# First projection: products in two PSUM homes, read there by squares and scaling, with ScalarE emptying both banks

### What does this kernel compute?

```python
x = x + L0_attention(x)      # cosine; the changed projection
x = x + L1_experts(x)
x = x + L2_attention(x)      # plain
x = x + L3_attention(x)      # cosine, own rows of a core: project_own, not touched

def L0_attention(x):         # one batch entry: 1024 rows of 256, 16 heads of 64
    xn = ln(x, g_norm)
    q = (xn @ Wq).reshape(n, 16, 64)
    k, v = xn @ Wkv[:, :64], xn @ Wkv[:, 64:]
    q = q / max(norm(q), 1e-12) * q_scale      # norm over the 64 of a head
    k = k / max(norm(k), 1e-12) * k_scale
    sim = 8 * q @ concat(null_key, k).T + bias
    attn = softmax(mask(sim))
    return ln((attn @ concat(null_value, v)).reshape(n, 1024) @ Wout, g_out)
```

### Which lines change?

The queries' products of tile t go to home t % 2 of two PSUM homes of two banks each. The copy to `qs` is gone: squares on ScalarE and the scaling on VectorE read PSUM. The products of tile t wait until tile t - 2 has been scaled. The warm-up matmuls now write bank 0 of `x_ps`. ScalarE empties both banks of `tr_ps`, in order, and VectorE none. In each engine's list the steps of the next tile stand first: ScalarE does squares(t+1), high halves(t), roots(t+1), empty(t) with both banks; VectorE does norms(t+1), low halves(t), scale(t+1) with the null scores. Tile 0 is squared, summed and scaled ahead of the largest value and of the placing of the keys, and TensorE turns the keys after the products of tile 1 instead of tile 0; it turns the largest value right behind them.

```diff
--- before.py
+++ after.py
@@ -681,9 +681,10 @@
     nk_sq = sb("nk_sq", [P, DH])
     nks = sb("nks", [P, 4])
     x_ps = ps("x_ps", [P, 2, ONE_BANK])
-    q_ps = ps("q_ps", [P, H * DH])
+    q_home = [ps(f"q_ps{n}", [P, H * DH]) for n in range(2 if cosine else 1)]
+    q_ps = q_home[-1]
     tr_ps = ps("tr_ps", [P, 2, ONE_BANK])
-    warm_ps = ps("warm_ps", [P, ONE_BANK])
+    warm_ps = x_ps[:, 0, :] if cosine else ps("warm_ps", [P, ONE_BANK])[:, :]
     tr16 = tr_ps[:, :, :].bitcast(F16)
     ones_made = sem("ones_made")
     (eps_ready, dve, var_ready, std_ready, rstd_ready, xn_ready, x_turned, xT_ready, null_sq, null_std, kv_product,
@@ -695,7 +696,6 @@
     turned = [sem("turned0"), sem("turned1")]
     emptied = [sem("emptied0"), sem("emptied1")]
     if cosine:
-        qs = sb("qs", [P, 2, H, DH])
         sq = sb("sq", [P, H, DH])
         ss = sb("ss", [P, H])
         nrm = sb("nrm", [P, H])
@@ -706,8 +706,8 @@
         xT_k = sb("xT_k", [P, KD, NT * P])
         QR = xT_k[:, :, :].bitcast(F16).rearrange("p a (h n) -> p a h n", n=P)
         first_in = sem("first_in")
-        q_product, q_taken, sq_ready, ss_ready, nrm_ready, qn_ready, q_hi, q_lo, null_sum, chain = (
-            sem(n) for n in ("q_product", "q_taken", "sq_ready", "ss_ready", "nrm_ready", "qn_ready", "q_hi", "q_lo",
+        q_product, null_taken, sq_ready, ss_ready, nrm_ready, qn_ready, q_hi, q_lo, null_sum, chain = (
+            sem(n) for n in ("q_product", "null_taken", "sq_ready", "ss_ready", "nrm_ready", "qn_ready", "q_hi", "q_lo",
                              "null_sum", "chain"))
     else:
         PAIRS = H // 2
@@ -727,6 +727,10 @@
             sem(n) for n in ("pair_product", "pair_split", "pair_lo_ready", "first_in", "later_made"))
 
     HALF = H // 2
+
+    def raw_queries(t):
+
+        return q_home[t % 2][:, :].rearrange("p (h n) -> p h n", h=H)
 
     block = keep["block"]
     @block.sync
@@ -871,7 +875,7 @@
             v.wait_ge(chain, t * 2 + 2)
 
             wait(v, q_hi, t - 1)
-            v.tensor_tensor(qn[:, t % 2, :, :], qs[:, t % 2, :, :], spread(rn[:, :], DH), ALU.mult).then_inc(qn_ready, 1)
+            v.tensor_tensor(qn[:, t % 2, :, :], raw_queries(t), spread(rn[:, :], DH), ALU.mult).then_inc(qn_ready, 1)
 
         def low_halves(t):
 
@@ -879,14 +883,9 @@
             v.scalar_tensor_tensor(out=QR[:, t % 2, :, DH:P], in0=qn[:, t % 2, :, :], scalar=Q_SCALE,
                                    in1=QR[:, t % 2, :, 0:DH], op0=ALU.mult, op1=ALU.subtract).then_inc(q_lo, 1)
 
-        def empty(t):
-
-            v.wait_ge(turned[1], 1 + t + 1)
-            v.tensor_copy(qT[:, t, HALF:H, :], tr16[:, 1, :].rearrange("p (a n) -> p a n", n=P)).then_inc(emptied[1], 1)
-
         def null_scores(t):
 
-            v.wait_ge(q_taken, t + 1)
+            v.wait_ge(null_taken, t + 1)
             v.tensor_tensor(ns[:, :], null_raw[:, t % 2, :], rn[:, :], ALU.mult).then_inc(null_sum, 1)
             v.wait_ge(null_sum, t + 1)
             v.scalar_tensor_tensor(out=NS[:, :, t], in0=ns[:, :], scalar=nks[:, 3:4],
@@ -901,16 +900,31 @@
                                    op0=ALU.mult, op1=ALU.subtract).then_inc(pair_lo_ready, 1)
 
         keys()
+        if cosine:
+            norms(0)
+            scale(0)
+            null_scores(0)
         largest_value()
         place_keys()
         if cosine:
+            def next_norms(t):
+
+                if t > 0:
+                    norms(t)
+
+            def next_scale(t):
+
+                if t > 0:
+                    scale(t)
+                    null_scores(t)
+
             def values(t):
 
                 if t == 0:
                     top_value()
                 if t == 1:
                     split_values()
-            pipelined(v, NQ, [(low_halves, 0), (norms, 1), (scale, 1), (empty, 0), (null_scores, 1), (values, 1)])
+            pipelined(v, NQ, [(next_norms, 1), (low_halves, 0), (next_scale, 1), (values, 1)])
         else:
             for j in range(PAIRS):
                 pair_low(j)
@@ -958,19 +972,13 @@
             a.wait_ge(turned[0], 1)
             a.activation(K1[:, :], tr16[:, 0, :], ACT.Copy).then_inc(emptied[0], 1)
 
-        def take_q(t):
+        def squares(t):
 
             a.wait_ge(q_product, t + 1)
-            wait(a, qn_ready, t - 1)
             wait(a, null_done, t - 1)
-            a.activation(null_raw[:, t % 2, :], x_ps[:, 1, 0:H], ACT.Copy)
-            a.activation(qs[:, t % 2, :, :], q_ps[:, :].rearrange("p (h n) -> p h n", h=H), ACT.Copy).then_inc(q_taken, 1)
-
-        def squares(t):
-
-            a.wait_ge(q_taken, t + 1)
+            a.activation(null_raw[:, t % 2, :], x_ps[:, 1, 0:H], ACT.Copy).then_inc(null_taken, 1)
             wait(a, ss_ready, t)
-            a.activation(sq[:, :, :], qs[:, t % 2, :, :], ACT.Square).then_inc(sq_ready, 1)
+            a.activation(sq[:, :, :], raw_queries(t), ACT.Square).then_inc(sq_ready, 1)
 
         def roots(t):
 
@@ -988,11 +996,12 @@
 
         def empty(t):
 
-            a.wait_ge(turned[0], 1 + t + 1)
-            heads = tr16[:, 0, :].rearrange("p (a n) -> p a n", n=P)
-            if t == NQ - 1:
-                a.activation(q2[0:DH, :, at(t, P)], heads[0:DH, 0:2, :], ACT.Copy)
-            a.activation(qT[:, t, 0:HALF, :], heads, ACT.Copy).then_inc(emptied[0], 1)
+            for bank in range(2):
+                a.wait_ge(turned[bank], 1 + t + 1)
+                heads = tr16[:, bank, :].rearrange("p (a n) -> p a n", n=P)
+                if t == NQ - 1 and bank == 0:
+                    a.activation(q2[0:DH, :, at(t, P)], heads[0:DH, 0:2, :], ACT.Copy)
+                a.activation(qT[:, t, bank * HALF:(bank + 1) * HALF, :], heads, ACT.Copy).then_inc(emptied[bank], 1)
 
         def pair_high(j):
 
@@ -1003,16 +1012,22 @@
                 a.wait_ge(first_in, 16 * 2)
             a.activation(pair_hi[j], pair_ps[j % 2], ACT.Copy, scale=Q_SCALE).then_inc(pair_split, 1)
 
-        def take_next_q(t):
+        def next_squares(t):
 
             if t > 0:
-                take_q(t)
+                squares(t)
+
+        def next_roots(t):
+
+            if t > 0:
+                roots(t)
 
         if cosine:
-            take_q(0)
+            squares(0)
+            roots(0)
         place_keys()
         if cosine:
-            pipelined(a, NQ, [(high_halves, 0), (squares, 1), (roots, 1), (take_next_q, 2), (empty, 0)])
+            pipelined(a, NQ, [(next_squares, 1), (high_halves, 0), (next_roots, 1), (empty, 0)])
         else:
             for j in range(PAIRS):
                 pair_high(j)
@@ -1033,7 +1048,7 @@
             if t == NT - 1:
                 last.then_inc(kv_product, 1)
 
-        keep_warm(pe, keep["zeros16"], warm_ps[:, :], 6)
+        keep_warm(pe, keep["zeros16"], warm_ps, 6)
         KV_LAG = 2
         for t in range(tiles + KV_LAG):
             if t < tiles:
@@ -1048,13 +1063,14 @@
 
         def products(t):
 
-            wait(pe, q_taken, t)
-            if t == 0:
+            if t == 1:
                 pe.wait_ge(kv_taken, 1)
+            wait(pe, qn_ready, t - 1)
             for c in range(H * DH // ONE_BANK):
                 cols = slice(c * ONE_BANK, (c + 1) * ONE_BANK)
                 for k in range(KD):
-                    pe.matmul(q_ps[:, cols], xT[:, k, at(t, P)], W[:, k, cols], start=k == 0, stop=k == KD - 1)
+                    pe.matmul(q_home[t % 2][:, cols], xT[:, k, at(t, P)], W[:, k, cols], start=k == 0, stop=k == KD - 1)
+            wait(pe, null_taken, t)
             for k in range(KD):
                 last = pe.matmul(x_ps[:, 1, 0:H], xT[:, k, at(t, P)], w_null[:, k, :], start=k == 0, stop=k == KD - 1)
             last.then_inc(q_product, 1)
@@ -1079,7 +1095,7 @@
 
         def turn_q(t):
 
-            keep_warm(pe, keep["zeros16"], warm_ps[:, :], {NQ - 2: 16, NQ - 1: 12}.get(t, 0))
+            keep_warm(pe, keep["zeros16"], warm_ps, {NQ - 2: 16, NQ - 1: 12}.get(t, 0))
             pe.wait_ge(q_lo, t + 1)
             for g in range(2):
                 pe.wait_ge(emptied[g], 1 + t)
@@ -1115,7 +1131,7 @@
                 if t == 1:
                     spread_value()
             pipelined(pe, NQ, [(products, 2), (keys_first, 2), (values, 1), (turn_q, 0)])
-            keep_warm(pe, keep["zeros16"], warm_ps[:, :], 8)
+            keep_warm(pe, keep["zeros16"], warm_ps, 8)
         else:
             pair_products(0)
             turn_keys()
```

### What does the profiler show before the change?

How to read it: one execution, slowest core, us unless ns; L and a number is a source line. 1 busy time by engine, 2 the same in 40 slices (tenths; PEclk the granted TensorE clock), 3 DMA queues, 4 the chain that set the end, 5 groups by cost and what they waited for, 6 DMA issues and landing times.

```text
span 839.5 us, 21675 instructions; the slowest of 8 cores (826.8 to 839.5 us)
## 1 busy us (share of the span) xinstructions
PE 764.3 (91%) x8103; PEld 582.9 (69%) x8103; DVE 676.6 (81%) x1492; ACT 570.4 (68%) x1234; POOL 422.0 (50%) x634
## 2 busy tenths in 40 slices
PE   5877898999999979899997989999999989777996
PEld 2425455887788869678885458888888879445775
DVE  7755898999999976578685469999999968575995
ACT  2336577999999965432334259999999942455993
POOL 1915003898899963409103836556655627001661
PEclk9878999999999999999999999999999999988999
DMA  5004002599944510203126829999999620114430
GB/s 140 0 9 107 4 7 55 90 181 174 180 111 115 115 27 1 63 1 90 63 51 187 178 51 259 247 242 264 220 246 251 132 61 1 51 17 149 150 119 14
DMA packets 122472, 92.87 MB, mean 111 GB/s; under 512 B 86332, under 2 KB 105048, under 8 KB 122368
## 3 DMA queue, kind: packets, MB, share of 16 engines
q1 hardware_dynamic: 121328, 90.44, 47.2%
q10 hardware_dynamic: 1040, 1.05, 0.5%
HBM read 71.70 MB, written 0.47 MB: 86 GB/s over the span
## 4 chain that ended last, share of the span: by engine, by line
PE 69%; DVE 15%; ACT 6%; DMA 4%; issue 4%; POOL 1%; SPq 0%; PEldq 0%; DVEq 0%; POOLq 0%; PEld 0%; ACTq 0%
PE L2a_t_ps L1638 6%; PE L2a_s_ps L1620 4%; PE L2a_s_ps L1624 4%; PE L0a_t_ps L1638 3%; PE L0a_s_ps L1620 3%; PE L0a_s_ps L1624 3%; PE L3a_t_ps L1638 2%; DVE L0a_prob L1697 2%; PE L2a_o_ps L1658 2%; PE L2a_o_ps L1660 2%; PE L2a_o_ps L1659 2%; PE L0a_o_ps L1658 1%; PE L3a_s_ps L1620 1%; PE tables_h_ps L605 1%; DMA L_q<-O 1%
## 5 line engine op out<-in xcount | busy, mean ns | idle before, releaser
L1697 DVE CUSTOM_DVE_ANT_0 L2a_prob<-L2a_s_ps,L_bias,NS 128x512 f32<-128x512 f32 (+7 forms) x128 | 100.4, 812 | 6.2 <-PE L2a_s_ps L1624 5.3
L1697 DVE CUSTOM_DVE_ANT_0 L0a_prob<-L0a_s_ps,L_bias,NS 128x512 f32<-128x512 f32 (+7 forms) x128 | 99.5, 807 | 7.3 <-PE L0a_s_ps L1624 7.1
L1737 ACT ACTIVATE L0a_prob<-L0a_prob,L0a_ext 128x512 f32<-128x512 f32 (+7 forms) x128 | 98.3, 772 | 2.8 <-DVE L0a_ext L1697 1.0
L1737 ACT ACTIVATE L2a_prob<-L2a_prob,L2a_ext 128x512 f32<-128x512 f32 (+7 forms) x128 | 97.7, 767 | 2.3 <-DVE L2a_ext L1697 2.1
L1638 PE MATMUL L2a_t_ps<-ident,L2a_prob 128*128 128x128 f32 x512 | 85.4, 280 | 0.2 <-ACT L2a_prob L1737 0.2
L1708 DVE SCALAR_TENSOR_TENSOR L2a_pT_lo<-L2a_t_ps,L2a_pT_hi 128x512 f16<-128x512 f32 x128 | 83.6, 684 | 1.3 <-ACT L2a_pT_hi L1748 1.2
L1748 ACT ACTIVATE L2a_pT_hi<-L2a_t_ps 128x512 f16<-128x512 f32 x128 | 75.1, 591 | 2.6 <-PE L2a_t_ps L1638 0.4
L1708 DVE SCALAR_TENSOR_TENSOR L0a_pT_lo<-L0a_t_ps,L0a_pT_hi 128x512 f16<-128x512 f32 x112 | 72.8, 685 | 1.7 <-ACT L0a_pT_hi L1748 1.7
L1638 PE MATMUL L0a_t_ps<-ident,L0a_prob 128*128 128x128 f32 x448 | 72.3, 278 | 0.0
L1748 ACT ACTIVATE L0a_pT_hi<-L0a_t_ps 128x512 f16<-128x512 f32 x112 | 64.1, 596 | 2.0 <-PE L0a_t_ps L1638 0.9
L1620 PE MATMUL L2a_s_ps<-K,O 128*128 128x512 f16 (+1 forms) x192 | 63.3, 330 | 1.7 <-DVE L2a_ext L1697 0.9
(11 more groups left out here) (542 smaller groups left out, 2688.5 us busy)
## 6 DMA issues: line engine op xcount, KB each, us to landing
L_bias<-table SPq DMA_DIRECT2D x32, 512.0 KB, 4.5
L_bias<-in_fside_16xSxS SPq DMA_DIRECT2D x16, 512.0 KB, 7.6
L_bias<-in_fside_16xSxS SPq DMA_DIRECT2D x16, 448.0 KB, 6.3
L_bias<-in_fside_16xSxS SPq DMA_DIRECT2D x16, 384.0 KB, 7.4
L_bias<-in_fside_16xSxS SPq DMA_DIRECT2D x16, 320.0 KB, 6.7
O<-shares SPq DMA_DIRECT2D x16, 256.0 KB, 3.4
L_bias<-in_fside_16xSxS SPq DMA_DIRECT2D x16, 256.0 KB, 5.6
L_q<-O SPq DMA_DIRECT2D x28, 128.0 KB, 3.5
```

What stands on the lines that cost most here:

```text
L1697: v.tensor_tensor_reduce(out=prob[par][:, at:at + n], in0=score_tile(p), in1=src, scale=unscale, scalar=NS[:, u, r:r + 1], op0=ALU.add, op ...
L1737: a.activation(prob[par][:, at:at + n], prob[par][:, at:at + n], ACT.Exp, bias=ext[par][:, r:r + 1], scale=-1.0, accum_out=rsum[u % 3][:, ...
```

### What were the times without the change?

| what | value |
|---|---|
| median of the runs | 840.33 us (lowest 839.03) |
| the profiled execution: its own time, span of its slowest core | 841.36 us, 839.5 us |
| spans of the 8 cores | 826.8 to 839.5 us |
| busy share of the span: TensorE, VectorE, ScalarE, GpSimd | 91%, 81%, 68%, 50% |
| `q_ps` products of L0 (L1057) | 64 matmuls, first at 73.9 us, last at 119.3 us |
| last ScalarE and VectorE emptying of the projection | start at 131.22 and 131.39 us |
| first score matmul of the attention behind it | 133.44 us |
| mean of: copy to `qs` (L967), squares (L973), scaling into `qn` (L874) | 1.02, 1.04, 1.22 us |

### Faster or slower?

Run time went up by 1.2%.

The changed kernel takes 1.0115 times the time of the kernel before (95% interval 1.0062 to 1.0168): 9.7 us more on a median of 839.7 us, with the interval from 5.2 to 14.1 us. Behind the ratio stand the mean of two executions after, 847.31 and 850.45 us, and of three before, 838.36, 839.03 and 840.33 us. The profiled execution took 847.31 us, against 841.36 us before; its slowest core spans 845.5 us, against 839.5 us.

The account below looks back on a forecast made before the run. The order in which ScalarE and VectorE hand work to each other was taken to set the projection's pace, not TensorE. Rounds +3 us, start about even, end +1: 840.3 + 4 = 844.3 us, range 840.8 to 847.5.

Parts of the forecast that it names:

- The direction: Whole kernel: forecast slower, 844.3 us against 840.3; chance of within 2% 0.97, slower by over 2% 0.02.
- the longer ring: Query pipeline of the first projection: squares, sum, low halves, turning, both emptyings, squares again; 6.1 us a tile, 0.6 more.
- The sum over the rounds: Query pipeline of the first projection: some five tiles at the pace of 6.1 us, together +3 us.
- The start: Start of the first projection: earlier products of tile 0 against TensorE's wait for the largest value, about even.
- Its two opposed parts: Projection start: tile 0's products a microsecond earlier; TensorE some 4.5 us idle before tile 2's products, such a group once 5.30.
- The end: Projection end: last tile's high halves behind both emptyings of the tile before, last two emptyings in series, +1 us.
- The two far ends: Whole kernel: the strongest way to not slower, 839.5 us, and TensorE's clock halving in every round, about 855 us.
- A half clock in every round: Projection rounds: TensorE's longer pauses could halve its clock, the products then set the pace, about 855 us.
- The 839.5 us on the other side: Strongest way to not slower: tile 2's products at 3.70 us, start gains 1.7 or more, ring near 5.6 us.
- the projection's term: First projection: its changes sum to +4 us, and a barrier behind the stage passes any change on to the end.
- The three terms: First projection: rounds +3 us, start about even, end +1 us.

### Why was the prediction wrong?

The changed kernel took 1.0115 times the time of the kernel before (1.0062 to 1.0168), 9.7 us more; the forecast was 4 us more, 844.3 us, with a range up to 847.5 us. The direction and the longer ring were right. The size was not.

**The main cause that the runs show: the projection of the first attention takes 3.0 us more on average, 69.0 instead of 66.0 us, because ScalarE's second emptying lies in the ring that sets the pace.** With VectorE emptying the second bank again and all else as changed, the projection took 64.7 us on undisturbed cores (those whose TensorE clock was not throttled), and their spans fell by 4.7 us. So the second emptying costs 4.3 us, and the rest of the change gains 1.3. What the 9.7 us hold beyond these 3.0 is not a cost that an average core pays: below it is taken apart.

**The longer ring, right.** It was argued that squares, sum, low halves, turning and both emptyings follow each other, 6.18 us by durations and about 6.1 with overlaps. The trace shows 6.03 us in every round, from the squares of one tile to those of the next:

```profile
108.69 1.22 DVE L883 SCALAR_TENSOR_TENSOR L0p_xT_k<-L0p_qn,L0p_xT_k 128x1024 f16<-128x1024 f32 x1
...
109.97 1.07 PE L1103 MATMUL L0p_tr_ps<-ident,L0p_xT_k 128*128 128x128 f16 x16 [0.35 <-DVE L0p_xT_k L883]
...
110.62 1.94 ACT L1004 ACTIVATE O<-L0p_tr_ps 128x1024 f16<-128x1024 f16 x2 [1.60 <-PE L0p_tr_ps L1103]
```

Each is released by the one before. In the changed kernel the copy of 1.02 us that was taken out saves nothing, since ScalarE spends the time waiting for the turning (1.60 us a round), and VectorE for the squares (1.69 us). No run takes the copy out alone.

**The sum over the rounds, two to three times too large.** Five rounds of 0.6 us more were put at 3 us; measured were 1.5 on six of the eight cores, and 1.05 averaged over all, as two cores of before had a slower round. Four rounds went from 5.48 to 6.03, but the first of the five had taken 6.76 us before and now takes 6.03. The splitting of the values, 2 us on VectorE, stood between squares and low halves before, as the slowest core of before shows:

```profile
94.71 1.07 ACT L973 ACTIVATE L0p_sq<-L0p_qs 128x1024 f32<-128x1024 f32 x1
...
95.51 0.69 DVE L858 TENSOR_TENSOR V<-L0p_v_scaled,V 128x512 f16<-128x512 f32 x1
96.12 1.22 DVE L879 SCALAR_TENSOR_TENSOR L0p_xT_k<-L0p_qn,L0p_xT_k 128x1024 f16<-128x1024 f32 x1
```

After, it falls into the time in which VectorE waits for the squares anyway. The forecast took one steady period for all five.

**The start, about right.** It was put at even; from the first key product to the squares of tile 2 it cost 0.5 us on average. Its two opposed parts were as argued: TensorE begins tile 0's products right behind the key products, and then stands idle for 4.33 us for the largest value, behind which eight products of 3.70 us took 6.06. The granted clock from 84 to 90 us was 0.50, which is 1.2 GHz. By the Trainium skill ("TensorE: Matmul & The Clock Gate", Part 1) the array runs at half clock after idleness. The trace agrees here, with 4.33 us of idleness and a clock of 0.50. With the largest value handled a step later the start took 24.0 instead of 27.4 us, so its head start of 3.4 us was there to be had.

**The end, a little too small.** +1 us was forecast, +1.45 measured: 11.5 us from the last squares to the first score of the attention instead of 10.05.

**The two far ends.** A half clock in every round, which would have given about 855 us, did not come: in the profiled execution every round of every core took 6.03 us, and in two further traces of the changed kernel one undisturbed core of six had a single round of 7.21. The 839.5 us on the other side do not follow from what was given for them: a ring of 5.6 us (+0.5), a gain of 1.7 us at the start and +1 at the end come to about 840.2.

**The step that failed: that the projection's term is the whole sum.** The three terms come to 3.0 us, less than the forecast's 4. That they pass through to the end of a core is shown: delaying the kernel before by 2.5 us at this place lengthened its undisturbed cores by 2.9 us (+-1.9), and 81 spans of such cores of the changed kernel have a mean 3.2 us (+-1.2) above 131 of the kernel before. But the kernel's time is the slowest of eight cores, and the forecast left out what moves that one.

Between the two profiled executions the slowest cores differ by 6.0 us: 3.1 in the projection and 2.6 in the first attention, whose code is not changed, and 0.3 in all the rest. In that attention the slowest core spent 167.6 us after and 164.9 before. Over all traces with the loads unchanged this stage took from 163.9 to 170.6 us on cores that were not throttled, and the late ones, 19 of 38, are just those on which an engine waited there for a load. Three of them are cores of the kernel before. With the experts' weights loaded behind every second head the stage took 163.9 to 164.0 us on all six such cores, and no engine waited for a load; this is one trace.

The other 3.7 us of the 9.7 lie in which executions were compared. The profiled execution of before took 841.36 us, 2.1 more than the mean of the three that the ratio rests on. And beside the profiled one of the changed kernel, 847.31 us, the ratio takes in one of 850.45, which lifts the mean by 1.6; its slowest core spans 848.6 us at a mean clock of 0.964, its other seven at most 844.0. A range of about +-3 us had no room for that, nor for a stage that moves by up to 6.7 us.

The Trainium skill ("HBM Reference", Specifications) has the two cores of a domain share the bandwidth of their HBM. Whether the loads met in this way no run shows: cores 6 and 7 were late together, 168.3 and 170.6 us, in one trace of the changed kernel while 4 and 5 had 163.9, but in its first trace core 6 took 165.4 us and core 7 163.9.

**What stays open.** Of the 9.7 us, 3.0 are the projection. The other 6.7 were measured as a difference of slowest cores in a few executions, and were not seen again as a cost of the average core. Whether the changed kernel's cores meet at the loads more often is not settled. Its undisturbed cores averaged 165.8 us in the first attention over three traces (14 cores), and four cores of the kernel with the largest value later 165.7; those of the kernel before averaged 164.2 in one (8 cores), with the delay 164.5 (6), and with two engines emptying 164.4 (6). That speaks for some such effect, of about 1.4 us, and the mean of the spans, 3.2 us (+-1.2) against 3.0 for the projection, leaves room for 1.4 at most.

### What carries over to other kernels?

Moving work off a busy engine gains nothing if what is left on it stands in a longer ring: write down, for one round, who releases whom until the first step comes again, and add the durations. Here the ring had one emptying too many, and giving it back to the engine that waited saved 4.3 us. Then ask which rounds are not the steady one. And remember that the time of a kernel on eight cores is that of the slowest: a stage that waits for loads on some cores can move it by as much as the change does, so a change of a few us is read from the means over undisturbed cores.

### What did the runs show of the hardware?

- TensorE's granted clock fell to 0.50 (1.2 GHz) also where the engine had only short pauses: with the largest value handled later, a group of products in the middle of the rounds took 5.40 us instead of 3.70, with the engine idle for 0.77 us ahead of the turning before it and for 0.56 us ahead of the group itself. On two cores of the kernel before, a group behind 1.29 us of idleness took 5.40 us too, and the round 6.91 us instead of 5.48; with two engines emptying, one round of two cores took 7.21 us instead of 5.52. Within one execution of one program some cores are hit and others not.
- The throttled level of 0.81 did not take all four cores of a die: with two engines emptying, cores 4 and 5 had a granted clock of 0.81 from 100 to 200 us, cores 6 and 7 of the same die 1.00.
- Reading float32 products from PSUM cost nothing more than reading them from SBUF: squares of 128 x 1024 took 1.04 us both ways, the scaling 1.22 us both ways.
- ScalarE's two emptyings in a row took 1.94 us together, 0.92 from one start to the next, where one alone takes 1.02.
